# Graph layer: a two-sided rule for when a block of nodes may be closed, and VectorE's work in the head reordered

### What does this kernel compute?

```python
h = relu(layernorm(x))
for t in range(3):
    msg = relu(h[src] @ W_e[t].T + b_e[t])          # kept where edge_type == t
    parts.append(segment_sum(msg, dst, N))
agg = concat([relu(h)] + parts, axis=1)             # 6250 x 512
updated = where(node_type == t, agg @ W_n[t].T + b_n[t], ...)
out = x + updated + h
```

### What was edited?

Three things. A group now counts for a block only if its assumed window can reach the block from either side; a matching upper bound on the group's lowest target enters the edge test (`AHEAD`), and the dense pieces end four steps earlier. Square roots of chunks 1 and 2 are taken by ScalarE before blocks 5 and 12, instead of 8 and 24. VectorE does all moments before it waits for the second chunk's roots, does the edge work ahead of its first `relu`, and puts the remaining edge work between its `relu`s.

```diff
+DEVIATE = (5, 12)
+AHEAD = 72
-    D0, D1 = 1, NS - 4
+    D0, D1 = 1, NS - 8
-    READY = [max(done_in(g) for g in range(G) if SLOPE * g - SLACK <= (i + 1) * P - 1) for i in range(NB)]
+    def touches(g, i):
+        return SLOPE * g - SLACK - MID <= (i + 1) * P - 1 and SLOPE * g + AHEAD + WG > i * P
+
+    READY = [max(done_in(g) for g in range(G) if touches(g, i)) for i in range(NB)]
@@ ScalarE, table loop
+                    if i + 1 in DEVIATE:
+                        deviations(DEVIATE.index(i + 1) + 1)
                     if i + 1 in CHUNKS:
-                        k = CHUNKS.index(i + 1) + 1
-                        deviations(k)
-                        act.wait_ge(norm_ok, k + 1)
+                        act.wait_ge(norm_ok, CHUNKS.index(i + 1) + 2)
                     norm(i + 1)
@@ VectorE, head
             for k in range(2):
                 dve.wait_ge(x_in[k], 16)
                 chunk_stats(CUTS[k], CUTS[k + 1])
-                inverses(k)
+                if k == 0:
+                    inverses(0)
             dve.wait_ge(x_in[2], 32)
-            i, last = CUTS[2], CUTS[3]
...
-            inverses(2)
+            chunk_stats(CUTS[2], CUTS[3])
+            inverses(1)
             three_rows(1, bn_3[:, :]).then_inc(bias_ok, 1)
...
-            relu(j)
             link(dve.tensor_reduce(mid[:, :], parts(e_dst, 2), AX_X, ALU.min))
             link(dve.tensor_reduce(lo[:, :], e_dst, AX_X, ALU.min))
+            inverses(2)
             link(... lo ...)
             link(... bound ...)
-            relu(j + 2)
+            link(dve.tensor_tensor(mid[:, :], lo[:, :], bound[:, :], ALU.subtract))
+            link(dve.tensor_scalar(mid[:, :], mid[:, :], float(SLACK + AHEAD), float(FAR), ALU.is_gt, ALU.mult))
+            link(dve.tensor_tensor(bound[:, :], bound[:, :], mid[:, :], ALU.add))
             for u in range(TPG): ... e_rel ...
-            relu(j + 4)
             link(... e_key ...)
-            relu(j + 6)
             link(... e_ok ...)
-            relu(j + 8)
             for u in range(TPG): ... e_ok ...
             link(m)
+            j = CHUNKS[1] - 3
+            relu(j)
             link(... e_key[:, sp_b, :] ...)
-            relu(j + 10)
+            relu(j + 2)
             ... e_key[:, sp_b, :] ... .then_inc(key_ok, 1)
...
+            relu(j + 4)  ... relu(j + 18)     # one before each of: e_hi; e_jlo 1; e_th; e_jlo 0;
...                                            # e_jlo 0 with e_ok; nt_f; e_ok; all_ok
             while j < NB:
                 relu(j)
                 j += 2
             for b in range(SB_):               # before: after e_th, ahead of e_jlo 0
                 a, z = span_of(b, 0, GD)
                 dve.tensor_copy(*take(key[:, a:z, :], b, SB_ + b, a, z)).then_inc(turn_d, 1)
```

More of the change, by code:

```diff
@@ L906, in _ @@
             link(m)
+            j = CHUNKS[1] - 3
+            relu(j)
             link(dve.scalar_tensor_tensor(out=e_key[:, sp_b, :], in0=e_typ[:, sp_b, :], scalar=float(WS),
                                           in1=e_rel[:, sp_b, :], op0=ALU.mult, op1=ALU.add))
-            relu(j + 10)
+            relu(j + 2)
             dve.scalar_tensor_tensor(out=e_key[:, sp_b, :], in0=e_key[:, sp_b, :], scalar=1.0, in1=e_ok[:, sp_b, :],
                                      op0=ALU.add, op1=ALU.mult).then_inc(key_ok, 1)
-            j += 12
+            relu(j + 4)
+            link(dve.tensor_scalar(e_hi, e_src[:, de_b, :], 7, None, ALU.arith_shift_right))
+            relu(j + 6)
+            dve.scalar_tensor_tensor(out=e_jlo[:, 1, :, :], in0=e_hi, scalar=-float(P), in1=e_src[:, de_b, :],
+                                     op0=ALU.mult, op1=ALU.add)
+            relu(j + 8)
+            link(dve.scalar_tensor_tensor(out=e_th, in0=e_typ[:, de_b, :], scalar=float(HB), in1=e_hi,
+                                          op0=ALU.mult, op1=ALU.add))
+            relu(j + 10)
+            for u in range(TPG):
+                m = dve.scalar_tensor_tensor(out=e_jlo[:, 0, :, u * P:(u + 1) * P], in0=parts(e_th, u),
+                                             scalar=float(WID[u]), in1=parts(e_rel[:, de_b, :], u),
+                                             op0=ALU.mult, op1=ALU.add)
+            link(m)
+            relu(j + 12)
+            link(dve.scalar_tensor_tensor(out=e_jlo[:, 0, :, :], in0=e_jlo[:, 0, :, :], scalar=1.0,
+                                          in1=e_ok[:, de_b, :], op0=ALU.add, op1=ALU.mult))
+            dve.sem_inc(jkey_ok, 1)
+            relu(j + 14)
+            dve.wait_ge(small_in, 32)
+            dve.tensor_copy(nt_f, nt_raw).then_inc(types_ok, 1)
+            relu(j + 16)
+            link(dve.scalar_tensor_tensor(out=e_ok, in0=e_typ, scalar=0.0, in1=e_ok, op0=ALU.is_lt, op1=ALU.max))
+            relu(j + 18)
+            dve.tensor_reduce(all_ok[:, :], e_ok.rearrange("p b j -> p (b j)"), AX_X, ALU.min).then_inc(ok_all, 1)
+            j += 20
             while j < NB:
@@ L920, in take @@
                 return to.rearrange("p g u -> p u g"), at
[L922 to L926, removed]
             for b in range(SB_):
@@ L929, in _ @@
                 dve.tensor_copy(*take(key[:, a:z, :], b, SB_ + b, a, z)).then_inc(turn_d, 1)
[L930 to L941, removed]
             dve.wait_ge(ctl_t, 1)
```

### What did one profiled run look like?

How to read it: one execution, slowest core, us unless ns; L and a number is a source line. 1 busy time by engine, 2 the same in 40 slices (tenths; PEclk the granted TensorE clock), 3 DMA queues, 4 the chain that set the end, 5 groups by cost and what they waited for, 6 DMA issues and landing times.

```text
span 1901.4 us, 27313 instructions
## 1 busy us (share of the span) xinstructions
PE 1562.6 (82%) x9388; PEld 1203.5 (63%) x9388; DVE 1016.1 (53%) x3408; ACT 564.5 (30%) x1093; POOL 1145.1 (60%) x1100
## 2 busy tenths in 40 slices
PE   7855889888789878888888888768888888989776
PEld 2334667666677667676767767657666676767433
DVE  4665555555555566554555555565555555645211
ACT  5534223222222243222222222342222222223000
POOL 0056766777667666676776666667667676766000
PEclk9967889989888988898889888879799898988777
DMA  5332111111111231111111112121111111111000
GB/s 195 125 102 65 46 45 50 46 48 48 48 45 48 58 100 43 48 50 45 48 48 48 48 50 57 53 81 51 46 48 49 47 50 46 48 48 46 12 20 15
DMA packets 79701, 105.18 MB, mean 55 GB/s; under 512 B 20278, under 2 KB 59349, under 8 KB 79563
## 3 DMA queue, kind: packets, MB, share of 16 engines
q0 software_dynamic: 34688, 71.11, 14.2%
q1 hardware_dynamic: 43997, 31.29, 5.2%
q10 hardware_dynamic: 878, 1.02, 0.2%
HBM read 90.53 MB, written 12.80 MB: 54 GB/s over the span
## 4 chain that ended last, share of the span: by engine, by line
PE 50%; DVE 20%; another core or an unknown queue 14%; issue 9%; ACT 4%; DVEq 1%; DMA 1%; ACTq 0%; SPq 0%
PE ps L563 17%; PE ps L549 12%; PE ps L535 8%; DVE arena L993 8%; PE ps L586 6%; DVE lhot L995 5%; DVE acc L977 2%; PE ps L482 2%; PE ps L584 2%; DVE xr L1032 2%; ACT arena L720 1%; DMA work<-message_table 1%; DVE onehot L965 1%; DVE work L1017 1%
## 5 line engine op out<-in xcount | busy, mean ns | idle before, releaser
L431 POOL DMA_INDIRECT rows<-message_table,idx x1084 | 1141.3, 1053 | 610.7 <-issue 297.2
L720 ACT CAST arena<-ps 128x500 f16<-128x500 f32 x792 | 428.2, 580 | 1061.5 <-PE ps L549 601.8
L563 PE MATMUL ps<-mem,arena 128*120 128x384 bf16 x3234 | 686.2, 355 | 45.9 <-issue 42.1
L563 PEld LDWEIGHTS ps<-mem,arena 128*120 128x120 f16 x3234 | 458.7, 148 | 169.5 <-issue 74.2
L549 PE MATMUL ps<-arena,lhot 128*128 128x200 bf16 (+1 forms) x3168 | 447.1, 293 | 83.0 <-issue 68.5
L977 DVE TENSOR_TENSOR acc<-ps,acc 128x20 f32 (+1 forms) x667 | 129.6, 194 | 626.2 <-remote 442.1
L993 DVE TENSOR_SCALAR arena<-iota_j,jkey 128x400 bf16<-128x400 f16 (+2 forms) x1584 | 438.6, 338 | 23.7 <-remote 14.0
L549 PEld LDWEIGHTS ps<-arena,lhot 128*128 128x128 bf16 x3168 | 335.5, 113 | 155.5 <-issue 105.6
L535 PE MATMUL ps<-onehot,rows 128*128 128x27 f32 x2168 | 292.0, 275 | 87.4 <-DVE acc L977 47.8
L535 PEld LDWEIGHTS ps<-onehot,rows 128*128 128x128 f32 x2168 | 295.9, 207 | 104.7 <-issue 99.9
L995 DVE TENSOR_TENSOR lhot<-iota_l,lkey 128x512 bf16<-128x512 f16 x396 | 269.0, 679 | 0.0
(11 more groups left out here) (106 smaller groups left out, 419.5 us busy)
## 6 DMA issues: line engine op xcount, KB each, us to landing
rows<-message_table,idx POOLq DMA_INDIRECT x1084
message_table<-work SPq DMA_DIRECT2D x48, 192.0 KB, 1.8
work<-message_table SPq DMA_DIRECT2D x18, 448.0 KB
xr<-in_x_dram SPq DMA_DIRECT2D x48, 64.0 KB
out_dram<-xr SPq DMA_DIRECT2D x48, 64.0 KB
work<-message_table SPq DMA_DIRECT2D x3, 384.0 KB
arena<-in_L_gnn_W_n_dram ACTq DMA_DIRECT2D x1, 768.0 KB, 8.3
acc<-in_src_dram SPq DMA_DIRECT2D x3, 256.0 KB
```

The costliest lines, as they stand in the source:

```text
L431: pool.indirect_dma_start(out=rows[:, g % SLOTS, u, :], out_offset=None, in_=table_rows, in_offset=bass.IndirectOffsetOnAxis(ap=idx[:, g, ...
L563: m = pe.matmul(psQ[q % 2][0:BG * WG, 0:3 * D], counts[q % 2][:, c * MC + e, :], planes[:, c * MC + e, :, :].rearrange("p v d -> p (v d)") ...
L720: act.copy(counts[q % 2][:, half * HH:(half + 1) * HH, k * WG:(k + 1) * WG], psB[m % 4][:, 0:HH * WG].rearrange("p (h w) -> p h w", w=WG)) ...
```

### What were the times without the change?

| what | value |
|---|---|
| median (range) of the runs | 1906.75 us (1899.34 to 1912.05) |
| profiled execution: time, span | 1903.47 us, 1901.4 us |
| busy: TensorE, VectorE, ScalarE, GpSimd | 1562.6, 1016.1, 564.5, 1145.1 us |
| granted clock, mean; from 1788 us to the end | 0.872; 0.75 |
| VectorE busy in 40 to 60 us; in 60 to 80 us | 3.02; 19.69 of 20 us |
| table products: a block every, at 15 to 45 us; at 47 to 55 us | 2.22 us; 1.21 us |
| last table product ends; first gathered products | 99.1 us; 121.3 us |

### What happened to the run time?

New time over old: 0.9536, so faster.

| | before | after |
|---|---|---|
| median of 10 runs each | 1907.56 us | 1804.89 us (1797.42 to 1816.94) |
| ratio of those runs (95% interval) | | 0.9536 (0.9486 to 0.9586) |
| a second measurement: medians of 7 and 4 runs | 1903.64 us | 1801.73 us |
| its ratio (95% interval) | | 0.9463 (0.9416 to 0.9510) |
| first gathered product starts | 121.2 us | 107.7 us |

The first ratio takes of the runs of before only those within 1.5% of the fastest, 1877.58 us; the medians give 0.9462, as the second measurement does, and 0.9463 is what the text compares by. The last three rows are of the two profiled executions, spans of 1901.4 and 1817.1 us; the changed one took 1819.11 us, some 14 us over the median of its kernel.

A forecast was written before the change was run, and what follows sets the result against it. The prediction took TensorE and its feeding chain to bound the main loop. From 1906.75 us it took net 41 us (tail 77 less, closings 40 back, four groups 4 off) and 14 us for the head: 1852 us, range 1832 to 1876.

The forecast's parts named there:

- Tail: After the last dense product: six closings, seven gathered groups and the last store take 57 us instead of 134, 77 us less.
- Head: Before the main loop: moments and edge work fit into VectorE's waits for square roots, 14 us less.
- Price of the closings in the loop: In the main loop: twelve closings moved among dense work cost TensorE about 3.3 us each, so 40 us come back.
- four groups at 4 us: In the main loop: four gathered groups leave it for the tail, taking 4 us off the loop.
- slower case: Among dense work: the closings' three VectorE steps delay one-hot building and cost 5 us each, giving 1874 us.

### Why was the prediction wrong?

The main cause of the outcome: twelve closings left the serial tail, where each takes 6.83 us, and the loop that took them up did not get longer. From the last dense product to the end the kernel went from 133.7 to 55.8 us; from the first gathered product to the last dense one it took 1655 us in the mean of three traces with the closings moved and 1657 us in the mean of two without. With the closing rule put in alone, on the old head, the kernel took 87 us less (76 to 98).

- **Tail: right.** The prediction counted six closings and seven gathered groups behind the last dense product, 57 us, so 77 us less; the trace has 55.8 us, so 78 us less, and 80 us with the rule put in alone.
- **Head: right in size, in part by luck.** Forecast 14 us. With the head alone changed, the kernel took 1901.99 against 1921.76 us, ratio 0.9927, 14 us less (6 to 22). The moments and the edge work did move into the waits for the square roots: the waits of 11.47 and 19.76 us became none and 4.18 us. But the prediction had TensorE wait from 60 to 80 us, and it was busy 15.7 of these 20 us, for a part at a granted clock of 0.50. The table was to end near 87 us, and ended at 79 to 82 us in four executions and at 92 us in two, by how long TensorE's products ran at their slow rate. The first gathered product came 13.5 us sooner in the profiled pair (121.2 and 107.7 us) and 24 us sooner with the head alone changed (97.0 us), in a trace whose loop was 21 us longer.
- **Price of the closings in the loop: the step that failed.** The prediction opened with "TensorE and its feeding chain bound the main loop" and so charged twelve moved closings 3.3 us each, "so 40 us come back"; less 4 us for four groups that leave the loop, it was to grow by 36 us. It grew by nothing: 1653.6, 1645.6 and (rule alone) 1664.9 us with the closings moved, 1646.5 and (head alone) 1667.8 us without, a spread of some 20 us within a kind. With eight of nine products of 20 late closings left out, the time stayed (0.9451 against 0.9463 of before, a difference of 2 us, uncertain by 15).
- **A second term of that step, four groups at 4 us, was too small.** The dense work now ends four steps sooner, so 264 gathered groups and not 268 lie ahead of the last dense product, and the four took 17.8 us in the kernel before. Counted from the first group to the 264th by VectorE's adds, the loop took 1622.2 and 1643.6 us without the moved closings and 1648.9, 1641.3 and 1660.2 us with them: 17 us more in the mean, no more than the spread of either kind. So the length that stayed is perhaps the sum of some 17 us for closings and dense work in fewer steps, and as much back for four groups. The products of the closings are not those 17 us: with most of them left out, the same count gives 1657.4 us.
- **What bounded the loop is shown only in part.** GpSimd, which issues the gathers, did not: of 1650 us it waited 211 us for TensorE to free a slot. TensorE did not wait for gathered rows either, which lay ready for 24 us in the median. Yet gathers lengthen the loop: with three of a group's four the kernel took 1487.23 us, 314 us less, and TensorE needed 386.8 us for the late stretch where it had been given 463. How a gather that nobody waits for costs about 1.2 us (314 us over 265 gathers) is open.
- **How it looked on TensorE.** It was 82% busy before, which was read as bound. Part of that was slack of another kind: thirteen closings added about 43 us of products in the late stretch, and 0.7 us to its length. Dense and gathered products took less time, at a granted clock of 0.94 for 0.90, and idle time fell from 65 to 53 us. The Trainium skill, "TensorE: Matmul & The Clock Gate", Part 1, says that the engine's clock rests at 1.2 GHz and activity releases it to 2.4. The trace agrees as far as it shows means between those levels that rise from 0.90 to 0.94, and to 1.00 where TensorE had 383.64 busy us of 386.80.
- **The limit of the room.** It wasn't bottomless: 20 closings with their products twice, some 60 us more, cost 36 us. GpSimd's waits for TensorE in the late stretch rose from 78 to 115 us. If gathers cost TensorE nothing, 387 + 60 = 447 us would have been enough for that stretch; it took 507.1 us.

The sum with the failed term corrected is 1907 - 78 - 14 = 1815 us; measured were 1805 and 1802. The 10 us left lie within the interval of the rule's part, 76 to 98 us, of which the tail explains 78; nothing is claimed for them. (The prediction's slower case, closings that "cost 5 us each, giving 1874 us", does not quite come out of its numbers: 5 us in place of 3.3 us for twelve closings gives 1872 us.)

What stays open: by which way the gathers take time from TensorE or from the engines that feed it. GpSimd is busy for 0.95 to 1.06 us with most gathers, 0.30 us apart. The Trainium skill, "DMA: Bandwidth & Descriptors", § SWDGE vs HWDGE vs iDMA, says that descriptors of DMAs issued from GpSimd are computed by a program on GpSimd. Whether that work or the transfers disturb the others, no run here separates.

### What carries over to other kernels?

A high busy share does not make an engine's time the loop's time. Before pricing work that moves into a loop by the engine it runs on, look for idle time and a mean clock below full in the stretch that takes it, and test the price from both sides: run it once without the work and once with the work doubled. Here the products left out gave 2 us and the products done twice cost 36 us, where TensorE's time was some 60 us each way. Work moved from a serial tail can be nearly free up to that slack and not beyond.

A wait that the profile can't name is not a wait for nothing. Look which counter the engine waits for there, and whether another engine that waits for the same counter starts in the same moment. Here that turned GpSimd's share of waits for TensorE from 3% into 13%, and took from it the part of the engine that sets the pace. Likewise, a run that leaves transfers out shows that they cost time, not how: look whether anybody waited for what they brought.

The Trainium skill, "Perfetto Trace Analysis", § Identifying the Most-Contended Engine, takes GpSimd's occupancy as a fair measure and warns of TensorE's. Both held here: GpSimd with its 60% waited for TensorE, and TensorE's 82% hid room for thirteen closings.

### What did the runs show of the hardware?

- A TensorE with slack looks busier than it must. The same dense stretch had 410.55 us of TensorE time at clock 0.94 with four gathers a group, and 383.64 us at 1.00 with three.
- Gathers by GpSimd lengthen a loop in which nobody waits for their rows: 265 of 1084 left out took 314 us off, though from the seventh group on the rows had landed at least 10 us before TensorE began their product.
- In the head the two products of a block took 1.65 us until some moment and 0.91 us after it, with TensorE busy nearly all along, and the moment differed: 21 to 27 us in four executions with the new head and 49 us in two, 23 and 47 us with the old head. The view gives a granted clock of 1.00 on both sides of it. Yet between 64 and 70 us in the kernel before, where the view gives 0.50, the pair took the same 1.65 us, and the trace's records of the clock begin only at the moment of the change, so the 1.00 ahead of it is no measurement. With the new head the first gathered product started at 96.5 to 99.5 us where the rise came early, and at 107.7 us in both where it came late. What sets the moment is open.
